# First feed-forward: ScalarE takes the four silus of a pair of tiles, then both gelus, and evicts both halves of the turned integers

### What does this kernel compute?

```python
def bitlinear158(x, w, b):
    xq = act_quant(rms_norm(x))        # rows scaled to integers of -128..127
    wq = weight_quant(w)               # -1, 0, 1 times one scale
    return jnp.einsum('bsd,od->bso', xq, wq) + b
h = jax.nn.silu(bitlinear158(x, w1, b1))       # 512 -> 2048
h = jax.nn.gelu(h, approximate=False)
h = layer_norm(h, ln_g, ln_b)
return bitlinear158(h, w2, b2)                 # 2048 -> 512
...
x = x + jnp.tanh(g_ffn[0]) * _L0_ffn_ref(_layernorm(x, axis=-1), ...)
```

### What was edited?

ScalarE's queue is put in another order: the four silus of a pair of tiles stand before its two gelus, with `squares(n - 2)` and both evictions of tile n - 2 between the silus, and `squares(n - 1)` behind the second `spread`. The eviction `second_half` goes from VectorE's queue to ScalarE's, as a Copy with a bias. `first_half` now waits for `y_done`, where both halves did, and `second_half` follows it. TensorE's and GpSimd's queues stay as they are.

```diff
 @block.vector
-            def second_half(n):
-                ...
-                dve.wait_ge(q2t_done, 2 * n + 2)
-                if n >= 2:
-                    dve.wait_ge(y_done, n - 1)
-                nc.vector.tensor_scalar(q2T[:, n % 2, IC // 2:, :]..., t2_ps[1][:].bitcast(int16),
-                                        -LIFT, None, ALU.add).then_inc(second_turned, 1)
...
                 sloped(n + 1)
-                second_half(n - 1)
                 affine(n + 1)
...
                 residual(n - 1)
-                second_half(n)
...
 @block.scalar
+            def second_half(n):
+                ...
+                act.wait_ge(q2t_done, 2 * n + 2)
+                nc.scalar.activation(q2T[:, n % 2, IC // 2:, :]..., t2_ps[1][:].bitcast(int16),
+                                     ACT.Copy, bias=-LIFT).then_inc(second_turned, 1)
...
                 n = 2 * p
                 silu(n, 0)
                 silu(n, 1)
+                squares(n - 2)
+                silu(n + 1, 0)
+                first_half(n - 2)
+                second_half(n - 2)
+                silu(n + 1, 1)
                 gelu(n)
-                squares(n - 2)
-                first_half(n - 2)
                 spread(n)
-                silu(n + 1, 0)
-                squares(n - 1)
                 gather(n + 2)
-                silu(n + 1, 1)
                 gelu(n + 1)
                 spread(n + 1)
+                squares(n - 1)
                 first_half(n - 1)
+                second_half(n - 1)
                 gather(n + 3)
```

More of the change, by code:

```diff
@@ L1114, in integers @@
                                         ALU.mult, ALU.add).then_inc(rounded, 1)
-            def second_half(n):
-                if not valid(n):
-                    return
-                dve.wait_ge(q2t_done, 2 * n + 2)
-                if n >= 2:
-                    dve.wait_ge(y_done, n - 1)
-                nc.vector.tensor_scalar(q2T[:, n % 2, IC // 2:, :].rearrange("p c n -> p (c n)"), t2_ps[1][:].bitcast(int16),
-                                        -LIFT, None, ALU.add).then_inc(second_turned, 1)
             def residual(n):
@@ L1179, in _ @@
             integers(END)
-            second_half(END - 1)
             sloped(END + 1)
@@ L1183, in _ @@
             residual(END - 1)
-            second_half(END)
             largest(END + 1)
@@ L1190, in _ @@
             prep.key_rest(dve, 0)
-            second_half(END + 1)
             for i in range(TILES):
@@ L1319, in first_half @@
                                      ACT.Copy, bias=-LIFT).then_inc(first_turned, 1)
+            def second_half(n):
+                if not valid(n):
+                    return
+                act.wait_ge(q2t_done, 2 * n + 2)
+                nc.scalar.activation(q2T[:, n % 2, IC // 2:, :].rearrange("p c n -> p (c n)"), t2_ps[1][:].bitcast(int16),
+                                     ACT.Copy, bias=-LIFT).then_inc(second_turned, 1)
             def scale(k):
@@ L1345, in _ @@
             silu(END, 1)
+            squares(END - 2)
+            silu(END + 1, 0)
+            first_half(END - 2)
+            second_half(END - 2)
+            silu(END + 1, 1)
             gelu(END)
-            squares(END - 2)
-            first_half(END - 2)
             spread(END)
[L1350 to L1353, removed]
             gelu(END + 1)
             spread(END + 1)
+            squares(END - 1)
+            first_half(END - 1)
+            second_half(END - 1)
             squares(END)
             first_half(END)
+            second_half(END)
             act.wait_ge(up_done, 2 * TOTAL)
@@ L1364, in _ @@
             first_half(END + 1)
+            second_half(END + 1)
             prep.query_heads(act, 0, 3)
```

### What did one profiled run look like?

The page is one execution under the profiler, slowest core; times in us unless marked ns, Lnnn a source line. Parts: engine busy times, 40 slices in busy tenths (PEclk is TensorE's granted clock), DMA queues, the critical chain, the costliest instruction groups (busy, mean ns, idle before and its releaser), DMA issues. The chain is left out here.

```text
span 805.9 us, 13636 instructions
## 1 busy us (share of the span) xinstructions
PE 655.1 (81%) x5140; PEld 360.5 (45%) x5174; DVE 641.9 (80%) x978; ACT 613.2 (76%) x813; POOL 381.4 (47%) x494
## 2 busy tenths in 40 slices
PE   8863276767748876679999998799999979999996
PEld 6431133334314432346555555456555544555553
DVE  3689999999999899887687578846655438999994
ACT  3787689999878998478886588649964626988885
POOL 0116516565587658366266136522211325666652
PEclk9977579899979998879999999899999989999999
DMA  8910220000000000532322012112210010001011
GB/s 302 406 18 0 82 75 2 0 1 1 1 0 1 0 1 1 182 97 72 102 88 87 1 37 73 50 37 77 80 41 1 2 37 1 27 27 40 27 40 52
DMA packets 21905, 43.72 MB, mean 54 GB/s; under 512 B 3920, under 2 KB 8528, under 8 KB 21072
## 3 DMA queue, kind: packets, MB, share of 16 engines
q1 hardware_dynamic: 21840, 42.85, 15.8%
HBM read 38.61 MB, written 4.19 MB: 53 GB/s over the span
## 5 line engine op out<-in xcount | busy, mean ns | idle before, releaser
L1740 DVE TENSOR_REDUCE c_nmax<-c_s 128x1 f32<-128x384 f32 (+3 forms) x176 | 108.5, 633 | 77.8 <-PE c_s L1957 77.6
L1857 ACT ACTIVATE c_probs<-c_e 128x512 f32<-128x512 f32 (+1 forms) x176 | 94.7, 559 | 51.1 <-PE c_e L1987 49.9
L1665 POOL TENSOR_TENSOR c_psum<-c_probs 128x1536 f32<-128x1536 f32 x16 | 56.7, 3541 | 134.0 <-ACT c_probs L1857 134.0
L1418 PE MATMUL b_y<-w2q,b_q2T 128*128 128x512 bf16 x254 | 70.7, 429 | 42.8 <-DVE b_q2T L1122 19.9
L1954 PE MATMUL c_s<-c_kT,c_qaT 96*128 96x128 f16 (+3 forms) x256 | 72.0, 314 | 22.5 <-DVE c_nmax L1740 21.3
L2306 PE MATMUL d_gu<-gateq,d_xqT 128*128 128x512 bf16 (+1 forms) x369 | 80.6, 360 | 2.8 <-issue 2.3
L1389 PE MATMUL b_up<-shared,b_xqT 128*128 128x512 bf16 x242 | 69.4, 407 | 3.5 <-ACT hidden L1284 2.4
L1985 PE MATMUL c_e<-c_qaT,c_kT 98*128 98x512 f16 (+3 forms) x256 | 68.9, 303 | 3.4 <-ACT c_qaT L1844 2.9
L1418 PEld LDWEIGHTS b_y<-w2q,b_q2T 128*128 128x128 bf16 x256 | 25.4, 106 | 79.1 <-issue 28.8
L1954 PEld LDWEIGHTS c_s<-c_kT,c_qaT 96*128 96x128 f16 x256 | 25.2, 100 | 67.9 <-DVE c_nmax L1740 45.8
L439 POOL TENSOR_TENSOR c_xsin<-c_xw,ssin 128x256 f32<-128x256 f32 x32 | 31.9, 1014 | 44.6 <-DVE c_xw L420 44.6
(11 more groups left out here) (245 smaller groups left out, 1839.6 us busy)
## 6 DMA issues: line engine op xcount, KB each, us to landing
c_stage<-in_gateT SPq DMA_DIRECT2D x16, 704.0 KB, 4.1
c_stage<-in_downT SPq DMA_DIRECT2D x6, 768.0 KB, 4.5
xs<-in_x SPq DMA_DIRECT2D x4, 1024.0 KB, 15.1
a_w1f<-in_w1T SPq DMA_DIRECT2D x2, 2048.0 KB, 17.1
hidden<-in_w2T SPq DMA_DIRECT2D x2, 2048.0 KB, 21.7
out<-xs SPq DMA_DIRECT2D x16, 256.0 KB, 2.0
b_ln_g<-in_ln_g SPq DMA_DIRECT2D x1, 1024.0 KB, 4.9
b_ln_b<-in_ln_b SPq DMA_DIRECT2D x1, 1024.0 KB, 7.1
```

The costliest lines, as they stand in the source:

```text
L1418: last = nc.tensor.matmul(y_ps[:], q2T[:, n % 2, c, :], w2q[:, c, :], start=(c == 0), stop=(c == IC - 1))
L1665: nc.gpsimd.tensor_tensor(psum[:], region(slot, 0)[:, :, P:], region(slot, 1), ALU.add).then_inc(psum_ready, 1)
L1740: nc.vector.tensor_reduce(nmax[:, G % 2, i, n:n + heads], s_ps[u % 2][:, 0:heads * (i + 1) * P].rearrange("p (n k) -> p n k", n=heads), ax ...
L1857: nc.scalar.activation(probs[:, G % 2, at:at + width], e_ps[fill % 3][:, 0:width], ACT.Exp).then_inc(e_read, 1)
```

### How fast was the old version?

| | before |
|---|---|
| median of 3 runs | 809.83 us (809.54 to 810.36) |
| span of the profiled execution | 805.9 us |
| TensorE busy in the span | 655.1 us (81%) |
| VectorE busy | 641.9 us (80%) |
| ScalarE busy | 613.2 us (76%) |
| GpSimd busy | 381.4 us (47%) |

### What happened to the run time?

About level: a run takes 0.44% more time than it did.

The changed kernel takes 814.1 us (median of 6 runs, 813.63 to 815.72) against 810.1 us of the kernel before beside it (809.27 to 812.46). The ratio is 1.0044, with a 95% interval of 1.0024 to 1.0064: about 4 us slower, where 9 us faster was forecast.

A forecast was written before the change was run, and what follows sets the result against it. The prediction took VectorE, busy 19.3 to 19.7 us of every 20 in the first feed-forward, as the limit. It summed 809.8 - 10.9 (evictions removed) + 2 (waits and late first gelu) to 801 us, range 795 to 809.

The forecast's parts named there:

- 10.9 us, nearly all of it on the path, since VectorE hardly idles.: First feed-forward: taking 16 second-half evictions at 681 ns off VectorE gains nearly all their 10.9 us.
- set TensorE's waits aside: First feed-forward: TensorE, busy 14 to 16 us of 20, sets the stage's length neither by waits nor by clock.
- 1 to 4 us off the gain: First feed-forward: VectorE and ScalarE now and then wait for each other, and the first gelu starts late; 1 to 4 us.
- the late first gelu: While the pipeline fills, the first gelu stands behind two more silus; counted within the 1 to 4 us.
- The way to the other side that was named: Late squares delay GpSimd's output_scale, deviation and VectorE's affine, at least 3 us in 8 pairs, 24 us; slower overall: 0.11.
- VectorE would reach `affine` late enough: Between a pair's tiles VectorE quantises the next inputs, so it reaches affine(n + 1) well after that tile's gelu.
- ScalarE 4.3 us lighter: ScalarE: 16 evictions add 16.2 us, 16 fewer table loads save 20.5 us; it does not become the limit by its sum.
- order and move as two terms to be added: On ScalarE, the moved evictions' 16.2 us were set against the new order's 20.5 us of saved table loads.

### Why was the prediction wrong?

**The main cause.** From the first silu to the last `residual` VectorE was busy 214.4 of 224.5 us (95%), but its work was not worth its duration. Cutting 6.5 us of eviction out of its queue, with everything else left alone, gained 1.0 us (at most 2.5), and moving all 10.9 us to ScalarE in the old order gained nothing (812.1 us, 1.0010 of before, 0.9993 to 1.0026). Close behind VectorE's own work end two rings of waits, told below, and the new order added costs of its own: `squares`, ScalarE's sum for a row's second scale, that come late to GpSimd (2.9 us by the ratios, 1.0044 against 1.0008 with that line moved back) and a first gelu that comes late (1.7 us by the ratios, 2.0 us in the trace). The intervals of these two touch or overlap that of the changed kernel, so their sizes are rough. No gain and these two costs make the measured 4 us within the uncertainty of the runs.

**"10.9 us, nearly all of it on the path, since VectorE hardly idles."** This step failed, and it carried the forecast. A busy share says that the engine is occupied, not that its neighbours could go faster. It was also read from three stretches with 19.3 to 19.7 us busy of every 20; between 260 and 280 us VectorE was busy only 16.0 us, and waited 3.55 us for GpSimd, before anything was changed. VectorE's waits grew from 5.8 to 17.7 us when 10.9 us of work left its queue.

The first ring runs through the one accumulator of the down product: TensorE cannot start a tile before VectorE's `residual` of the tile before has read it, and VectorE's next `residual` waits for that product. Half of the evictions stood between the late `residual` of one pair and the early one of the next. TensorE's waits for the `residual` grew from 3.5 to 32.7 us, and with the squares moved back VectorE waited 10.7 us for the product. The forecast had set TensorE's waits aside because TensorE was busy only 14 to 16 us of 20.

The second ring belongs to the pairs that prepare queries (4 to 6, counted from 0): VectorE weights a query tile, GpSimd turns it, prepares the next inputs, adds the bias and only then makes `b_dq`, the scale that the `residual` needs, and `b_rstd`, which `affine` needs; VectorE waits for both. From the weighting in pair 5 to the first `residual` of pair 6 that took 12.44 us before the change, and 12.14 us after it, although an eviction of 0.68 us had gone from between. Putting the `residual` behind `affine`, with the squares moved back, took the waits for the product from 10.7 to 0.6 us, and the waits for `b_rstd` rose from 1.0 to 9.3 us; 2.1 us were gained.

What stays open: no run removed both rings at once, so what VectorE's time would be worth without them was not measured. And with the 6.5 us of eviction cut in the kernel before, the trace shows only 2.7 us more of VectorE's waits; where the rest went is not shown.

**The waits, "1 to 4 us off the gain".** The right kind of term, of the wrong size: 11.9 us of added waits, 2.0 of them the late first gelu, which the text had named.

**The way to the other side that was named.** Late squares were to hold up GpSimd's `output_scale`, and through it VectorE's `affine`, by at least 3 us in each pair. The way was there, with a smaller price. The squares behind the second `spread` did hold up GpSimd's later work, which waited 38.6 us for them, against 4.2 us before. The price was put at 24 us and given a small chance; it was 2.9 us. The forecast said that VectorE would reach `affine` late enough; in most pairs it did, with one wait of 3.1 us there, and the rest came by a way not thought of, the turning of the keys in GpSimd's queue and a `b_dq` 3.4 us late. That second way does not need the late squares: with the eviction moved alone, in the old order with its early squares, VectorE waited 3.86 us at the same `residual`.

**ScalarE 4.3 us lighter.** Borne out and without effect. 16 loads of a table instead of 32, at 1,283 ns, against 16 evictions at 1,021 ns; taking another 10.5 us from ScalarE gained nothing (815.9 us). ScalarE was ahead: it waited 26.3 us for its gathers, the evictions of the turned inputs, where before the change it had waited 17.6 us for the first half of the turned integers and 0.6 us for gathers.

**The order and the move belong together.** The new order with the eviction left on VectorE took 830.3 us: ScalarE then waited 51.0 us for up products, and TensorE, in whose queue up products stand behind the work on that eviction, 28.0 us for the eviction. The text treated order and move as two terms to be added; the order's price depends on who evicts.

The Trainium skill's page "Perfetto Trace Analysis", section "Optimizing Scalar/DVE Operations", says that handing work to ScalarE may make sense when VectorE is saturated. Here VectorE was busy 95% of the stage and the move alone gained nothing.

### What carries over to other kernels?

Before pricing work that leaves the busiest engine, follow the two or three loops that come back to it: if its next wait is released by a chain that starts at its own earlier instruction and is nearly as long, time taken from between the two is not gained. The cheap test is to shorten the instruction in question alone and time that, before reordering anything: here 6.5 us less work bought 1 us, and 2.5 us at most. When an instruction is put later in one queue, look at what stands behind its reader in the reader's queue; here GpSimd's waiting for a statistic of one tile held up the keys in its queue, and with them a scale that VectorE waited for over 20 us later.

### What did the runs show of the hardware?

A down product that started after long idling was slow, and that can lengthen the first ring. In the changed kernel the up products are done early, TensorE then stands idle for 8.69 us until the residual, and the down product starts slow. TensorE's timeline of the changed kernel, and the granted clock there (PEclk, the third number from the end):

```profile
245.54 3.46 PE L1417 MATMUL b_y<-w2q,b_q2T 128*128 128x512 bf16 x8 [8.69 <-DVE xs L1122]
248.84 0.61 PE L1404 MATMUL b_t<-ident_b,hidden 128*128 128x128 bf16 x8
249.28 1.89 PE L1417 MATMUL b_y<-w2q,b_q2T 128*128 128x512 bf16 x8
```

```profile
245.54:249.00 3.46, 3.46 (x11) 1.35 (x12) 3.39 (x8) 0.00 (x0) 3.31 (x4) 0.54 0.00 0
249.28:251.20 1.92, 1.90 (x11) 0.69 (x8) 0.94 (x1) 0.00 (x0) 1.61 (x4) 1.00 0.00 0
```

The first 8 products ran at a granted 0.54, so for most of the time at 1.2 GHz, and took 3.46 us; the next 8 ran at 1.00, 2.4 GHz, in 1.89 us. Before the change the same 8 products stood right behind the up products:

```profile
246.53 1.89 PE L1418 MATMUL b_y<-w2q,b_q2T 128*128 128x512 bf16 x8
```

These 8 products took 1.57 us less before the change, at a granted clock of 1.00, but they also began later: 1.71 us after the end of the `residual`, because the up products stood ahead of them, against 0.06 us after it. From the start of the `residual` to the end of the second 8 products both kernels took the same, 6.50 us before and 6.43 us after. It is otherwise in pair 6 (counted from 0), where the up products were done ahead of the `residual` before the change too; first the kernel before, then the changed kernel with the squares moved back:

```profile
272.50 1.90 PE L1418 MATMUL b_y<-w2q,b_q2T 128*128 128x512 bf16 x8 [1.10 <-DVE xs L1131]
...
274.68 1.89 PE L1418 MATMUL b_y<-w2q,b_q2T 128*128 128x512 bf16 x8
```

```profile
271.22 3.60 PE L1417 MATMUL b_y<-w2q,b_q2T 128*128 128x512 bf16 x8 [5.19 <-DVE xs L1122]
...
275.46 2.00 PE L1417 MATMUL b_y<-w2q,b_q2T 128*128 128x512 bf16 x8
```

After 1.10 us of idling the product was ready 4.87 us after the start of the `residual`, after 5.19 us of idling 7.03 us after it; from 271.22 to 274.60 us the granted clock was 0.50, that is 1.2 GHz. It cost little there, since `b_dq`, for which the same `residual` waits, was ready only 0.23 us ahead of the product. The Trainium skill's page "TensorE: Matmul & The Clock Gate", section "Part 1: The HAM clock gate", says that an idle array drops to 1.2 GHz; the rows agree.

Instructions of VectorE and GpSimd that overlap can be longer than usual, on either side. VectorE's rounding of tile 10 took 2.37 us at 260.15 us, against 1.29 us as a rule, while a GpSimd addition of 1.27 us ran from 260.17. An instruction on two numbers per partition took 1.21 instead of 0.17 us at 201.02, under a GpSimd addition that ran from 200.94 to 202.21. GpSimd's power on one number per partition took 2.54 us at 306.01, against 0.55 us as a rule, under a pass of VectorE that ran from 305.80 to 308.14. Not every pair does this: in the kernel before, VectorE's largest-value pass at 282.21 took its usual 2.29 us over a GpSimd addition that began at 282.99. In sum VectorE's instructions other than the evictions took about 3 us longer in the first feed-forward of the changed kernel than before. The Trainium skill's page "SBUF — State Buffer", section "SBUF: two separate sides", says that the two engines share one pair of ports, which the first to come holds for its whole instruction, where VectorE's instruction runs in a two-port mode or reads two inputs from SBUF. The second and the third case fit that; in the first, VectorE began 0.02 us ahead of GpSimd and was lengthened all the same. No run here tests it.

A switch of ScalarE's table costs its 1,283 ns and little else: in the changed kernel a load starts at 261.28 us, right behind an instruction that ends at 261.25, and the silu behind it starts at 262.57. The Trainium skill's page "ScalarE: Activation LUTs", section "What ACT_TABLE_LOAD costs", adds a drain of about 1,380 ns to each switch. By that figure the 16 loads saved would have been an estimated 42.6 us of ScalarE's time instead of 20.5; the trace shows no such drain here, and the measurement decides.
